# A graph network's first stage: neighbours' lists fetched and tested later, preparations cut into pieces, and another order of sorting

### What does this kernel compute?

```python
x = _layernorm(x + _L0_gnn_ref(x, src, dst, ...), axis=-1)
x = _layernorm(x + _L1_gnn_ref(x, edge_index, ...), axis=-1)
x = _layernorm(x + _L2_gnn_ref(x, edge_index, ...), axis=-1)
x = _layernorm(x + _L3_gnn_ref(x, edge_index, ...), axis=-1)
...
# L0: sum over neighbours, two matrices, then a normalisation over all nodes
neigh = jax.ops.segment_sum(node_feats[src], dst, num_segments=n)
h = (1.0 + eps) * node_feats + neigh
h = jax.nn.relu(h @ W1 + b1) @ W2 + b2
mean = jnp.mean(h, axis=0)
var = jnp.mean(jnp.square(h - mean), axis=0)
h = (h - mean) * jax.lax.rsqrt(var + BN_EPS) * gamma + beta
...
# L1 to L3 (L1 holds two such steps): attention over a node's neighbours
h = (x @ W).reshape(n, heads, ch)
e = jax.nn.leaky_relu(es[src] + ed[dst], SLOPE)
w = jnp.exp(e - m[dst])
alpha = w / den[dst]
out = jax.ops.segment_sum(h[src] * alpha[:, :, None], dst, num_segments=n)
```

### What was edited?

- Of the 280 fetches of neighbours' lists, 2 a group stay in the first stage (48 in all); the other 232 are issued at the start of the second stage, 12 a step. The test of the lists moves to step 26 of the second stage on VectorE, and the first gathers for t = 1 wait for it. Its violations are counted apart (`late_viol`) and are added to the flag by one more matmul and three small operations at the end.
- Both sets of lists get a buffer of their own (`lists_buf`), which is also the last of the six gather buffers.
- VectorE's preparations become a generator; one piece runs after an evacuation, two after a group's fourth. The sorts of the nodes without neighbours run one or two a group.
- The nodes with neighbours are sorted with a flipped key, from the last column on, so that the own lists can be fetched from the last column on: 19 a group from group 14.
- The empty row becomes eight rows.

```diff
             firsts = same[0][:, 0:N_ROWS]
-            mine = word[0][:, 0:4 * R].rearrange("p (n w) -> p n w", w=4)
-            theirs = [word[1][:, 0:4 * R].rearrange("p (n w) -> p n w", w=4)]
-            for k in range(1, LEV):
-                at = 4 * sum(CAPS[1:k])
-                theirs.append(word[2][:, at:at + 4 * CAPS[k]].rearrange("p (n w) -> p n w", w=4))
...
-            MINE_FROM, MINE_TO = 16, 21
-            fetches = [(k, j) for k in range(LEV) for j in range(CAPS[k])]
+            MINE_FROM, MINE_TO = 14, 21
 
             def fetched(g):
-                return min(len(fetches), 12 * max(0, g - MINE_TO - 3))
+
+                return 2 * max(0, g - MINE_TO - 3)
...
-                        if g == 15:
+                        if g == 11:
                             at_least(e, "lists", 4)
                             landed(e.dma_start(lists_dram.rearrange("(p n) w -> p n w", p=P), lists), "lists_out")
...
-                        at_least(e, "perm", g + 1)
+                        at_least(e, "perm", min(g + 1, ISO))
+                        if g >= ISO:
+                            at_least(e, "perm_up", CON)
...
                         if g >= MINE_FROM and n_mine < R:
                             if g == MINE_FROM:
-                                at_least(e, "perm", G)
                                 at_least(e, "lists_out", 16)
-                            while n_mine < min(R, 31 * (g - MINE_FROM + 1)):
-                                j = R0 + n_mine
-                                landed(e.indirect_dma_start(mine[:, n_mine, :], None, lists_dram,
+                            while n_mine < min(R, 19 * (g - MINE_FROM + 1)):
+
+                                c = CON - 1 - n_mine // NB
+                                at_least(e, "perm_up", n_mine // NB + 1)
+                                j = R0 + c * NB + n_mine % NB
+                                landed(e.indirect_dma_start(mine[:, j - R0, :], None, lists_dram,
                                                             by_index(perm[:, j:j + 1])), "mine_in")
                                 n_mine += 1
...
-                    link(tt(key[:], key[:], loc[:], ALU.add))
-                    link(tt(key[:], key[:], own[:], ALU.mult))
+                    link(tt(spare[:], key[:], loc[:], ALU.add))
+                    link(tt(key[:], spare[:], own[:], ALU.mult))
+                    FLIP = float(1 << 22)
+
+                    def sort_up(q):
+
+                        c = G - 1 - q
+                        these = best[:, c * NB:(c + 1) * NB]
+                        link(e.max(these, key_up))
+                        go(e.match_replace(key_up, these, key_up, 0.0))
+                        go(ts(best_i[:], these, -1.0, FLIP, ALU.mult, ALU.add))
+                        settle()
+                        link(ts(best_c[:], best_i[:], 511, None, ALU.bitwise_and))
+                        done(ts(perm[:, c * NB:(c + 1) * NB], best_c[:], base_node, None, ALU.add), "perm_up")
 
...
                     def compact(bit):
 
                         s, mask = 1 << bit, win
                         link(ts(mask[:], word[3][:], 15 - bit, 31, ALU.logical_shift_left, ALU.arith_shift_right))
                         go(tt(moving[:], word[3][:], mask[:], ALU.bitwise_and))
-                        for i in range(3):
+                        go(e.copy_predicated(word[0][:, 0:N - s], mask[:, s:N], word[0][:, s:N]))
+                        yield
+                        for i in range(1, 3):
                             go(e.copy_predicated(word[i][:, 0:N - s], mask[:, s:N], word[i][:, s:N]))
                         settle()
                         link(tt(word[3][:], word[3][:], moving[:], ALU.bitwise_xor))
                         link(tt(word[3][:, 0:N - s], word[3][:, 0:N - s], moving[:, s:N], ALU.bitwise_or))
+                        yield
...
 
+                    def preparations():
+
+                        yield from neighbours()
+                        yield from places()
+                        for bit in range(9):
+                            yield from compact(bit)
+                        publish()
+                        yield
+                        for q in range(CON):
+                            sort_up(q)
+                            yield
+                        for t in range(1, 5):
+                            attention(t)
+                            yield
+                            split_bias(t)
+                            yield
+                        plus_identity()
+                        yield
...
                         sort(g)
+                    go(ts(key_up, spare[:], -1.0, FLIP, ALU.mult, ALU.add))
                     at_least(e, "weights_in", 16 * 26)
                     link(ts(fac[:], fac[:], 2.0, None, ALU.add))
                     e.sem_inc(sem("fac"), 1)
+                    link(tt(key_up, key_up, own[:], ALU.mult))
+                    preparing = preparations()
                     n_sorted = 3
                     for g in range(G):
                         if ISO <= g + 1 < G:
                             add_neighbours(g + 1 - ISO)
                         for i in range(4):
                             evac(4 * g + i)
+                            if n_sorted < ISO and (i == 0 or (i == 2 and n_sorted < g + 6)):
+                                sort(n_sorted)
+                                n_sorted += 1
+                            else:
+                                next(preparing, None)
+                                if i == 3:
+                                    next(preparing, None)
                         sum_up(g)
                         if g == 21:
 
@@ -745,30 +790,8 @@
                             sum_squares(g - 1)
                         if g == 22:
                             link(ts(sum_hh, sum_hh, is_real[:, 0:1], None, ALU.mult))
-                        while n_sorted < min(G, 3 + 4 * (g + 1)):
-                            sort(n_sorted)
-                            n_sorted += 1
-                        if g == 1:
-                            neighbours()
-                        if g == 2:
-                            places()
-                        if 3 <= g < 12:
-                            compact(g - 3)
-                        if g == 12:
-                            publish()
-                        if 13 <= g < 17:
-                            attention(g - 12)
-                            split_bias(g - 12)
-                        if g == 17:
-                            plus_identity()
                         if g == MINE_TO:
                             unpack_mine()
-                        if g == 46:
-                            at_least(e, "theirs_in", 16 * len(fetches))
-                            check_mutual(0)
-                        if g == 47:
-                            for k in range(1, LEV):
-                                check_mutual(k)
                     sum_squares(G - 1)
...
                         if v.t == 1:
                             at_least(e, "no_row_out", 64)
+                            at_least(e, "checked", 1)
...
                     for s in range(-3, steps + TO_TAKE + 1):
+                        for k, j in fetches[fetched(G - 1) + 12 * (s + 3):fetched(G - 1) + 12 * (s + 4)]:
+                            landed(e.indirect_dma_start(theirs[k][:, j, :], None, lists_dram,
+                                                        by_index(nbr[k][:, j:j + 1])), "theirs_in")
                         for v, k in gather_at.get(s, []):
                             gather(v, k)
                         scatter(unit(s - TO_PRODUCT))
...
 
                     for s in range(steps + TO_TAKE + 1):
+                        if s == CHECK:
+                            at_least(e, "theirs_in", 16 * len(fetches))
+                            for k in range(LEV):
+                                check_mutual(k)
```

More of the change, by code:

```diff
@@ L207, in fast_path @@
     DUMMY = P * R
+    NO_ROWS = 8
     ROW = 128
@@ L229, in fast_path @@
     x_dram = {t: dram(f"x{t}", P, R, C) for t in (1, 2, 3)}
-    rows_dram = {t: dram(f"rows{t}", DUMMY + 1, RW) for t in range(1, 5)}
+    rows_dram = {t: dram(f"rows{t}", DUMMY + NO_ROWS, RW) for t in range(1, 5)}
     sems = {}
@@ L251, in landed, with lists_of @@
         ins.then_inc(sem(name), 16)
+    def lists_of(ap):
+        return flat(ap).bitcast(U16).rearrange("p (n s) -> p n s", s=8)
     def by_index(ap):
@@ L297, in fast_path @@
         viol = sb("viol", [P, 16])
+        late_viol = sb("late_viol", [P, 16])
+        lists_buf = sb("lists_buf", [P, NB, RW])
+        flat_lists = flat(lists_buf[:]).bitcast(I32)
+        mine = flat_lists[:, 0:4 * R].rearrange("p (n w) -> p n w", w=4)
+        theirs = []
+        for k in range(LEV):
+            at = 4 * (R + sum(CAPS[:k]))
+            theirs.append(flat_lists[:, at:at + 4 * CAPS[k]].rearrange("p (n w) -> p n w", w=4))
```

(63 more changed lines are left out.)

### What does the profiler show before the change?

The page is one execution under the profiler, slowest core; times in us unless marked ns, Lnnn a source line. Parts: engine busy times, 40 slices in busy tenths (PEclk is TensorE's granted clock), DMA queues, the critical chain, the costliest instruction groups (busy, mean ns, idle before and its releaser), DMA issues. The chain is left out here.

```text
span 5388.1 us, 54223 instructions
## 1 busy us (share of the span) xinstructions
PE 3645.3 (68%) x18054; PEld 3011.3 (56%) x18054; DVE 3205.9 (60%) x5970; ACT 2412.4 (45%) x5027; POOL 3102.7 (58%) x2666
## 2 busy tenths in 40 slices
PE   5588967998875526996856876677774678424342
PEld 4477856887764425775645665555653556323231
DVE  4766421332221117876859769699596796954864
ACT  1222322332221104776846755556564466533443
POOL 3112477777777760006848458485555663786877
PEclk9799988999987768998977988888887789757666
DMA  4122323643344435966647379577686587455452
GB/s 118 62 87 79 109 61 96 121 134 113 108 115 104 87 70 206 320 243 182 190 99 221 112 181 334 142 234 256 160 301 169 165 283 183 158 194 107 147 161 105
DMA packets 293643, 850.91 MB, mean 158 GB/s; under 512 B 61444, under 2 KB 171150, under 8 KB 238830
## 3 DMA queue, kind: packets, MB, share of 16 engines
q1 hardware_dynamic: 158222, 550.94, 27.7%
q0 software_dynamic: 129088, 292.36, 24.0%
q10 hardware_dynamic: 6048, 4.07, 0.4%
HBM read 520.08 MB, written 327.09 MB: 157 GB/s over the span
## 5 line engine op out<-in xcount | busy, mean ns | idle before, releaser
L1050 POOL DMA_INDIRECT f_got<-fast_rows,f_pos x1120 | 1378.9, 1231 | 1099.1 <-DMA fast_rows<-f_row 425.4
L1371 PE MATMUL f_psum<-f_WG,f_xTs 128*128 128x264 f32 x2944 | 806.8, 407 | 216.4 <-ACT f_xTs L1308 165.5
L1383 PE MATMUL f_psum<-f_WG,f_xTs 128*128 128x256 f32 x2496 | 685.4, 408 | 285.5 <-ACT f_xTs L1308 190.7
L867 PE MATMUL f_psum<-f_W,f_hid 128*128 128x256 f32 x3136 | 732.2, 388 | 92.5 <-DVE f_z L704 92.5
L857 PE MATMUL f_psum<-f_xT,f_W 128*128 128x256 f32 x3136 | 750.9, 395 | 1.3 <-ACT f_xT L799 1.3
L1371 PEld LDWEIGHTS f_psum<-f_WG,f_xTs 128*128 128x128 f32 x2944 | 528.4, 200 | 356.5 <-ACT f_xTs L1308 183.8
L867 PEld LDWEIGHTS f_psum<-f_W,f_hid 128*128 128x128 f32 x3136 | 611.4, 195 | 183.1 <-issue 96.3
L436 POOL DMA_INDIRECT f_xg<-x,f_perm x392 | 386.6, 986 | 522.4 <-DVE f_perm L569 375.1
L1383 PEld LDWEIGHTS f_psum<-f_WG,f_xTs 128*128 128x128 f32 x2496 | 459.7, 205 | 397.3 <-ACT f_xTs L1308 204.6
L704 DVE COPY f_z<-f_psum 128x512 f32<-128x512 f32 x196 | 132.7, 689 | 889.6 <-PE f_psum L867 889.0
L857 PEld LDWEIGHTS f_psum<-f_xT,f_W 128*128 128x128 f32 x3136 | 612.3, 201 | 84.5 <-ACT f_xT L799 1.7
(11 more groups left out here) (230 smaller groups left out, 5549.6 us busy)
## 6 DMA issues: line engine op xcount, KB each, us to landing
f_res<-fast_x SPq DMA_DIRECT2D x118, 1024.0 KB
fast_rows<-f_row SPq DMA_DIRECT2D x92, 1056.0 KB, 5.6
f_own<-fast_rows SPq DMA_DIRECT2D x92, 1056.0 KB, 8.5
fast_x<-f_own SPq DMA_DIRECT2D x69, 1024.0 KB, 5.3
fast_x<-f_xg SPq DMA_DIRECT2D x49, 1024.0 KB, 5.9
fast_h<-f_z SPq DMA_DIRECT2D x49, 1024.0 KB, 4.3
f_iso<-fast_h SPq DMA_DIRECT2D x26, 1024.0 KB, 10.6
f_own<-fast_h SPq DMA_DIRECT2D x23, 1024.0 KB, 9.0
```

Source lines behind the costliest of these rows:

```text
L867: ins = e.matmul(psum[:, at:at + C], hid[n % 2][:, f, j * P:(j + 1) * P], W2[:, f, :], start=(f == 0), stop=(f == FC - 1))
L1050: landed(e.indirect_dma_start(got[n % GOT][:, j, :], None, rows_dram[v.t], by_index(pos[k][:, col:col + 1])), f"got_in{n % GOT}")
L1371: e.matmul(p[:, i * 512:i * 512 + RW], xT[n % 3][:, k, i * P:(i + 1) * P], WG[v.t + 1][:, k, :], start=(k == 0), stop=False)
L1383: e.matmul(p[:, at:at + C], xT[n % 3][:, k, i * P:(i + 1) * P], w, start=(k == 0), stop=False)
```

### How long did it take before?

| | before |
|---|---|
| median of three runs | 5400.68 us (5398.85 to 5404.41) |
| the profiled execution's own time | 5389.85 us |
| its span | 5388.1 us |
| TensorE busy | 3645.3 us (68%) |
| VectorE busy | 3205.9 us (60%) |
| GpSimd busy | 3102.7 us (58%) |
| ScalarE busy | 2412.4 us (45%) |
| mean granted TensorE clock | 0.842 |

### What was predicted before the run?

The prediction took GpSimd's small DMA issues to bound the first stage's second half, with TensorE taking over in the middle after the change. Its sum was 5,400 - 310 (first stage) + 70 (second stage) = 5,160 us, range 5,075 to 5,265.

### What happened to the run time?

The kernel now needs 4.8% less time.

| | before | after |
|---|---|---|
| median of four runs | 5399.77 us | 5137.57 us (5135.22 to 5146.49) |
| span of the profiled execution | 5388.1 us | 5135.3 us |
| first stage, up to GpSimd's first instruction of the second | 2067.1 us | 1668.7 us |
| second stage | 3321.0 us | 3466.6 us |
| of it, up to the first gather for t = 1 | 371.3 us | 504.9 us |

The kernel takes 0.9517 of its time before (95% interval 0.95 to 0.9533). The first stage became 398 us shorter and the second 146 us longer; the spans of the profiled executions differ by 253 us, the medians by 262.

What follows compares the result with a forecast made beforehand.

Steps and rivals of the forecast that it cites:

- GpSimd sets the pace of the second half of the first stage: First stage, second half: GpSimd issues small indirect DMAs back to back, 1.35 us per list fetch; VectorE waits 306 us.
- Of the 314 us of fetches moved, not all comes off, because TensorE takes over: First stage: 232 fetches at 1.35 us leave; TensorE's 29 us per group then exceeds GpSimd's 24 in the middle.
- Smaller preparations and the earlier own lists: First stage, ahead of the middle where TensorE takes over: these two give back perhaps 100 us.
- The stage ends 310 us sooner: First stage: GpSimd's last issue comes near 1,690 us instead of 2,002, so the stage ends some 310 us sooner.
- The second stage gives back 70 us, 55 of wait and 15 of test: Second stage: VectorE reaches the test after 263 us, fetches need 314 or more; wait about 55 us, test some 15.
- busy DMA: Second stage, moved fetches: they need 314 us or more beside it; in the slower case VectorE is held over 350 us.
- The sum, 5160 us: Whole kernel: 5,400 less 310 us in the first stage plus 70 us in the second gives 5,160 us.

### Why the time fell by 262 us, and where the prediction's sizes missed

The main cause of the gain is that the first stage ran 398 us shorter, by two parts of nearly equal worth. With the later fetch and test of the neighbours' lists alone the first stage was 200 us shorter; with the small pieces, the order of sorting and the spread fetch of own lists alone, 195 us; with both, 398 us. The main cost, which made the second stage 146 us longer, is one wait: VectorE stood 121.8 us at step 26 of that stage until the moved fetches had landed. With the test at step 36 the wait was 47.0 us and the kernel took 5050.84 us instead of 5137.57.

**GpSimd sets the pace of the second half of the first stage: right.** With all 280 fetches left in that stage and everything else changed, it ended at 1872 us instead of 1669, and VectorE waited 425 us there for neighbour rows instead of 161.

**Of the 314 us of fetches moved, not all comes off, because TensorE takes over: right, and now sized.** The later fetch alone took 200 us off the stage. In that kernel GpSimd waited 79 us for VectorE's sums, where before it waited for none of them, and TensorE waited for those sums 4 times, 131 us, instead of 17 times, 298 us. Issues taken from a queue were worth their time here only until the next engine in line was the slower one.

**Smaller preparations and the earlier own lists give "perhaps 100 us": mis-sized; they gave 195.** Before, VectorE's blocks cost TensorE 92.5 us of waits for evacuations up to 620 us, and the stretch, with its waits, ran at a mean granted clock of 0.90, in part at the lower of two levels, 1.2 GHz; after, 8.5 us, at 1.00 (2.4 GHz). A second wait was overlooked: 80.1 us for gathered rows between 620 and 950 us, since 31 fetches of own lists a group held up GpSimd's gathers of rows. With only that bunching put back into the changed kernel, 57.5 us of it returned and the second stage began 59 us later. So of the 195 us about 59 belong to the spread own lists, and the rest, some 136, to the pieces and the new order of sorting; these two, and the eight empty rows, were not tried apart. The waits alone, 92.5 + 80.1 = 173 us, would have come near to the sum.

**The stage ends 310 us sooner: it was 398,** by that term alone: 200 us for the fetches, about what was left for them, and 195 instead of 100 for the rest.

**The second stage gives back 70 us, 55 of wait and 15 of test: right in mechanism, mis-sized; it was 146.** The test took 14 us and VectorE came to it 266 us after the stage's start, where 263 was said. But the fetches needed 386 us instead of 314, 1.66 us each instead of 1.35, and so no longer fit into the 371 us in which GpSimd had been idle. The prediction named busy DMA as what might slow them. The trace shows another cause. In the timeline after (start, duration, engine, line, operation), GpSimd's fetches stand between VectorE's instructions:

```profile
1902.51 2.28 DVE L1242 TENSOR_TENSOR f_own<-f_own,f_bn_mul 128x2048 f32<-128x2048 f32 x1
...
1902.69 2.92 POOL L1097 DMA_INDIRECT f_lists_buf<-fast_lists,f_nbr  x1 [0.30 <-issue]
...
1904.83 2.29 DVE L1243 TENSOR_TENSOR f_own<-f_own,f_bn_add 128x2048 f32<-128x2048 f32 x1
...
1905.92 2.02 POOL L1097 DMA_INDIRECT f_lists_buf<-fast_lists,f_nbr  x1 [0.30 <-issue]
...
1907.15 2.29 DVE L1252 TENSOR_TENSOR f_own<-f_own,f_res 128x2048 f32<-128x2048 f32 x1
...
1908.24 2.02 POOL L1097 DMA_INDIRECT f_lists_buf<-fast_lists,f_nbr  x1 [0.30 <-issue]
...
1909.48 2.71 DVE L1263 BATCH_NORM_STATS2 f_stats<-f_own 128x6 f32<-128x256 f32 x8
...
1910.57 0.94 POOL L1097 DMA_INDIRECT f_lists_buf<-fast_lists,f_nbr  x1 [0.30 <-issue]
```

A fetch that starts beside a TENSOR_TENSOR of 2.3 us ends 0.82 us after that instruction has ended (1902.51 + 2.28 + 0.82 = 1905.61 = 1902.69 + 2.92, and so the next two); beside the statistics, which read one tensor, it takes 0.94 us. Of the 232 fetches, 98 had a VectorE instruction with two tensors beside them for 0.3 us or more of their first 0.9, and took 1.85 us on average; the other 134, beside other instructions or none, took 0.94. Of the 98, 63 took over 1.1 us, all beside instructions of 128x2048 elements with both tensors in SBUF; of the 134, none did. DMA isn't the reason: with VectorE idle from 1935 us on, and DMA as busy as before (columns: length; busy and count of PE, PEld, DVE, ACT, POOL; granted clock; DMA share; GB/s), each of the last 93 fetches took 0.94 or 0.95 us.

```profile
1900.00:1910.00 10.00, 9.45 (x55) 7.50 (x53) 9.79 (x16) 7.80 (x17) 8.59 (x5) 1.00 0.91 296
1935.00:1950.00 15.00, 14.26 (x81) 11.45 (x80) 0.00 (x0) 12.43 (x27) 11.32 (x12) 1.00 0.91 203
1950.00:1960.00 10.00, 2.23 (x16) 1.68 (x13) 0.00 (x0) 1.54 (x3) 7.55 (x8) 0.71 1.04 303
```

Counting the fetches by 50 us (length, busy and count, clock, DMA share, GB/s) says the same: 25 while VectorE works, 40 once it waits for them.

```profile
1800.00:1850.00 50.00, 42.69 (x25) 1.00 0.93 320
...
1950.00:2000.00 50.00, 37.75 (x40) 0.54 0.34 82
```

The Trainium skill has this rule: in SBUF — State Buffer, section "Who interferes with whom", a VectorE instruction with two inputs in SBUF contends with a GpSimd instruction that reads SBUF, and one with at most one, outside VectorE's two-port modes, does not; the shared pair of ports is an exclusive lock. The trace agrees, with 1.85 against 0.94 us.

Wait and test account for 136 us. Up to the first gather for t = 1 the second stage was 134 us longer; another 12 us came after it and stay unexplained. With the later fetch alone they were 7 us, with the pieces alone none.

**The sum, 5160 us, against 5138:** two terms missed, by 88 us one way and 76 us the other, and largely cancelled. That the sum came so near is luck and says little about either.

### What carries over to other kernels?

When small DMA issues are moved to a time in which their engine is idle, ask first who waits for the last of them and when: the idle time here (371 us) was nearly what the fetches took (386 us), but the reader came after 266 us, and ten steps of delay for the reader were worth 87 us. Cost the issues at the rate of the place they go to, beside the other engine's work there, and not at that of the place they leave. And list every wait of the bottleneck engine by stretch before sizing a gain: the wait by evacuations was counted here, and that for gathered rows, nearly as long (80 us against 92), was not.

### What did the runs show of the hardware?

GpSimd's issue of an indirect DMA of 128 rows of 16 bytes took 0.94 us, with 0.30 us between two, at a DMA share of 0.12 as at 0.91 and above; what stretched it, to between 1.9 and 3.0 us, was a VectorE instruction of 2.3 us with two tensors in SBUF, until 0.82 us after its end in the three fetches shown. One tensor from PSUM and one from SBUF did not: 69 gathers of rows later in the changed kernel's second stage stood beside such an instruction and took 0.95 us on average, none over 1.1.
